# A four-layer transformer kernel on one core: bf16 parts in the third feed-forward, a re-cut first stage, and another order of the program's end

## What was changed

1. The start projects one batch at a time, forms its similarity, and puts fold steps between: (0,0) to (0,3), (1,0) and (1,3) now run in the start, in banks 7 and 6 in turn, the graph's turn in bank 5. `fold(0, 3)` stands ahead of `graph_turn(0)`, `fold(1, 0)` behind it, `fold(1, 3)` behind the first turn. DVE normalises the graph's rows between its rounds. SP issues the first two fold groups first.
2. The ten other fold steps all run in batch 0 of MoE, two in each chunk from c = 3 on. Batches 1 and 2 have none. The first normalisation of latent attention stands in MoE's last chunk.
3. Latent attention's first keys go to bank 7 instead of bank 6, and two ups of the ternary stage stand among its last items.
4. In the ternary stage the ternary weights w1 and w2 are bf16, and the rows are split in three bf16 parts, high (ACT, `high_part`), middle and low (POOL, `parts_of`, three operations on 128x512). An up is now 12 bf16 matmuls of 256 columns. Downs stay fp32 and run two chunks behind. The loop is written out, with three banks for ups and two for the results.
5. The first two `late_scores` stand among the last chunks of the ternary stage. The first queries go from PSUM straight into their masked form on ACT. Two bias additions and one normalisation move from DVE to POOL.
6. In a late round, PE's `job_turn(r)` moves from ahead of the scores' transposes to the end of item p=5, and ACT copies `job_mixed` ahead of the exponents of item p=1.
7. At the end `late_output(7)` comes first (bank 0), then job 7's last steps, and job 8's normalisation moves from POOL to DVE.

```diff
 def biases_before(what, r):
-    order = []
+    order = [("late", 0), ("late", 1)]
...
 def late_fills():
-        if p == 5 and r:
-            order.append((7, "job_turn", r, 0))
         if p == 6 and r:
             order.append((7, "job_down", r, 0))
...
+        if p == 5 and r:
+            order.append((7, "job_turn", r, 0))
         if p == 7:
             order.append((7, "den_turn", r, 0))
-    order += [(7, "den", ROUNDS - 1, 0), (7, "job_mixed", ROUNDS - 1, 0), (7, "job_y", ROUNDS - 1, 0), (7, "y", ROUNDS - 1, 0)]
+    order += [(7, "den", ROUNDS - 1, 0), (0, "y", ROUNDS - 1, 0), (7, "job_mixed", ROUNDS - 1, 0), (2, "job_y", ROUNDS - 1, 0)]
...
+START_FOLDS = [(0, 0), (0, 1), (0, 2), (0, 3), (1, 0), (1, 3)]
+LATER_FOLDS = [(1, 1), (1, 2), (2, 0), (2, 3), (2, 1), (2, 2), (3, 0), (3, 3), (3, 1), (3, 2)]
...
         @block.gpsimd
+            def parts_of(b):
+                bank, value = fill_at("ternary", "turn", b - 1) if b else fill_at("latent", "turn", NB - 1)
+                pool.wait_ge(drained[bank], value)
...
+                pool.tensor_tensor(rest, x, high, ALU.subtract).then_inc(part_split, 1)
+                pool.wait_ge(part_split, 2 * b + 1)
+                pool.tensor_copy(mid, rest).then_inc(part_split, 1)
+                pool.wait_ge(part_split, 2 * b + 2)
+                pool.tensor_tensor(low, rest, mid, ALU.subtract).then_inc(parts_ready, 1)
...
         @block.scalar
+            def high_part(b, bank, value):
+                act.wait_ge(filled[bank], value)
+                act.activation(XB[b % 2][:, 0, :], PS[:, bank, :], ACT.Copy)
...
         @block.tensor
+            for b in range(2):
+                projected(b)
+                similarity(b)
+            projected(2)
+            fold(0, 0)
+            similarity(2)
+            projected(3)
+            fold(0, 1)
+            similarity(3)
+            fold(0, 2)
+            fold(0, 3)
+            pe.wait_ge(first_loaded, 16 * N_FIRST)
             graph_turn(0)
-            fold(0, 3)
+            fold(1, 0)
             turn(1, fill_at("moe", "turn", -1)[1] - 1)
+            fold(1, 3)
...
+            def up1(g):
+                b, k = g // CH1, g % CH1
+                m = min(P, H1 - k * P)
...
+                if k == 0:
+                    pe.wait_ge(parts_ready, b + 1)
+                bank = begin("ternary", "up", b, k)
+                for w in range(2):
+                    for c in range(2):
+                        for part in range(3):
+                            last = mm(PS[0:m, bank, w * S:(w + 1) * S], w12b[:, 2 * w + c, k * P:k * P + m],
+                                      XB[b % 2][:, part, c * S:(c + 1) * S], start=c == 0 and part == 0,
+                                      stop=c == 1 and part == 2)
...
-            late_scores(0)
+            for g in range(2, CHUNKS):
+                b, k = g // CH1, g % CH1
+                if g == CHUNKS - 1:
+                    late_scores(0)
+                    down1(g - 3)
+                up1(g)
+                if g < CHUNKS - 2:
+                    down1(g - 2)
+                if k == 2:
+                    turn(next_no("ternary", b), fill_at("ternary", "turn", b)[1] - 1)
+            down1(CHUNKS - 3)
+            down1(CHUNKS - 2)
...
             late_scores(1)
+            down1(CHUNKS - 1)
...
             denominators(ROUNDS - 1)
+            late_output(ROUNDS - 1)
             job_mixed(ROUNDS - 1)
             job_y(ROUNDS - 1)
-            late_output(ROUNDS - 1)
             job_turn(ROUNDS)
```

More of the change, by code:

```diff
@@ L192, in moe_fills @@
         if b + 1 < NB:
-            order += [("fold", b + 1, k) for k in range(4)] + [("graph", b + 1, 0)]
+            order += [("fold", n, k) for n, k in (LATER_FOLDS if b == 0 else ())] + [("graph", b + 1, 0)]
         else:
@@ L197, in moe_fills, with ternary_fills @@
     return [("moe",) + key for key in order]
+CHUNKS = NB * CH1
+def ternary_fills():
+    order = []
+    for g in range(CHUNKS):
+        order.append((2 + g % 3, "up", g // CH1, g % CH1))
+        if g >= 2 and (g - 2) % CH1 == 0:
+            b = (g - 2) // CH1
+            order += [(5 + b % 2, "y", b, 0), (7, "turn", b, 0)]
+    return order
 def all_fills():
     banks = {k: ["start"] for k in range(8)}
+    for m, (n, k) in enumerate(START_FOLDS):
+        banks[7 - m % 2].append(("begin", "fold", n, k))
+    banks[5].append(("begin", "graph", 0, 0))
     banks[7] += moe_fills()
     for phase in PHASES:
-        if phase in ("latent", "late"):
-            for bank, what, b, k in latent_fills() if phase == "latent" else late_fills():
+        if phase != "moe":
+            for bank, what, b, k in {"latent": latent_fills, "ternary": ternary_fills, "late": late_fills}[phase]():
                 banks[bank].append((phase, what, b, k))
@@ L363, in build @@
         NML, DENL = cut(P, 2, 4), cut(P, 2, 2 * NH)
+        w12b = half(cut, P, 4, H1)
+        XB = [half(cut, P, 3, 2 * S) for _ in range(2)]
         cut = areas(W_g[:, :, :].rearrange("p a b -> p (a b)"), 0)
@@ L434, in build @@
         tanh1_ready = sem("tanh1_ready")
+        part_split, parts_ready = sem("part_split"), sem("parts_ready")
         exp_ready, weighted = sem("exp_ready"), sem("weighted")
         block = ctx.enter_context(nc.Block())
[L438 to L442, removed]
         def next_no(phase, b):
@@ L614, in _ @@
                     masks(r + 1)
-                if r:
+                if r == ROUNDS:
+                    rstd(NORMALISED.index(("job", r)))
+                elif r:
                     kind, of = job(r)
-                    normalise("job", r, of, XN, fill_at("late", *(("job_turn", r - 1) if r > 1 else ("turn", 1))))
+                    normalise("job", r, of, XN, fill_at("late", "job_turn", r - 1) if r > 1 else fill_at("ternary", "turn", NB - 1))
                     if kind == "lora":
@@ L1004, in _ @@
             start(0)
-            for r in range(rounds):
-                graph_round(0, r)
+            graph_round(0, 0)
             dve.wait_ge(gates_ready, 1)
@@ L1015, in _ @@
             stats(0)
-            graph_round(0, rounds)
+            graph_round(0, 1)
+            graph_round(0, 2)
+            graph_norm(0)
+            for r in range(3, rounds + 1):
+                graph_round(0, r)
             graph_mask(0)
-            graph_norm(0)
             graph_add(0)
@@ L1363, in _ @@
             job_weights(ROUNDS - 1)
-            job_output(ROUNDS - 1)
             mixed(ROUNDS - 1)
             stats(NB - 1, NORMALISED.index(("job", ROUNDS)))
+            bank, turned = fill_at("late", "job_turn", ROUNDS - 1)
+            normalise(NORMALISED.index(("job", ROUNDS)), NB - 1, turned, bank)
+            job_output(ROUNDS - 1)
             job_down(ROUNDS)
@@ L1883, in _ @@
                     late_keys(r + 1)
-                if p == 5 and r:
-                    job_turn(r)
                 if p == 6 and r:
@@ L1899, in _ @@
                     late_context(r + 1)
+                if p == 5 and r:
+                    job_turn(r)
                 if p == 7:
```

381 lines of the change are left out of this document (210 added, 171 removed).

## The program it belongs to

```python
x = x + tanh(g_xattn[0]) * graph_attention(ctx, layernorm(x))     # a 256x256 matrix per batch applied to x; top 76 of 256
x = x + tanh(g_ffn[0])   * moe(layernorm(x))                      # 16 experts of 176, top 6, and a shared one
x = x + tanh(g_xattn[1]) * latent_attention(layernorm(x), ctx)    # 16 heads over a 64-wide latent
x = x + tanh(g_ffn[1])   * bitlinear_ffn(layernorm(x))            # the "ternary" stage
x = x + tanh(g_xattn[2]) * grouped_attention(layernorm(x), ctx)   # late rounds r = 0..3
x = x + tanh(g_ffn[2])   * lora_experts(layernorm(x))             # jobs 1..4
x = x + tanh(g_xattn[3]) * causal_attention(layernorm(x), ctx)    # late rounds r = 4..7
x = x + tanh(g_ffn[3])   * adapter_experts(layernorm(x))          # jobs 5..8

def bitlinear_ffn(x):            # q(w): every weight becomes -1, 0 or 1
    hidden = sigmoid(x @ q(w1).T) * (x @ q(w2).T)                 # 256 -> 704
    return hidden @ q(w3).T                                       # 704 -> 256
```

## Baseline

| | us |
|---|---|
| median of 3 runs | 875.55 (875.4 to 877.6) |
| the profiled execution | 877.72 |
| its span, first to last instruction | 875.6 |
| PE busy | 808.7 (92% of the span) |
| DVE busy | 507.1 (58%) |
| ACT busy | 355.4 (41%) |
| POOL busy | 139.6 (16%) |
| mean granted clock of PE | 0.969 |

### One profiled run, no edit

How to read it: one execution, slowest core, us unless ns; L and a number is a source line. 1 busy time by engine, 2 the same in 40 slices (tenths; PEclk the granted TensorE clock), 3 DMA queues, 4 the chain that set the end, 5 groups by cost and what they waited for, 6 DMA issues and landing times.

```text
span 875.6 us, 13499 instructions
## 1 busy us (share of the span) xinstructions
PE 808.7 (92%) x4982; PEld 622.1 (71%) x4982; DVE 507.1 (58%) x1189; ACT 355.4 (41%) x1172; POOL 139.6 (16%) x146
## 2 busy tenths in 40 slices
PE   6799999999999999899997899998999999999973
PEld 3688888888888887677675567885667666666742
DVE  4677657657765534455567642325777664674742
ACT  2211111111111111667664661115887775675730
POOL 0000120000000000000019700001343233232001
PEclk9999999999999999999999999997999999999985
DMA  8970200000011002300000000000000000000000
GB/s 281 375 174 3 82 1 1 1 1 1 1 60 40 0 1 80 104 1 1 1 1 1 1 1 1 1 0 0 2 1 2 1 1 1 1 2 13 5 23 12
DMA packets 16175, 28.02 MB, mean 32 GB/s; under 512 B 3648, under 2 KB 11824, under 8 KB 15856
## 3 DMA queue, kind: packets, MB, share of 16 engines
q1 hardware_dynamic: 16112, 27.19, 9.7%
HBM read 26.13 MB, written 1.05 MB: 31 GB/s over the span
## 4 chain that ended last, share of the span: by engine, by line
PE 80%; DVE 8%; ACT 7%; issue 2%; POOL 1%; DMA 0%; SPq 0%; ACTq 0%; DVEq 0%; POOLq 0%
PE PS L1478 20%; PE PS L1502 10%; PE PS L1707 5%; PE PS L1731 5%; PE PS L1682 5%; PE PS L1567 3%; PE PS L1757 3%; ACT arena L734 3%; PE PS L1672 3%; ACT arena L816 2%; PE PS L1583 2%; DVE arena L1150 2%; PE PS L1611 2%; PE PS L1599 2%; PE PS L1626 2%
## 5 line engine op out<-in xcount | busy, mean ns | idle before, releaser
L656 ACT ACTIVATE arena<-PS 128x256 f32<-128x256 f32 (+3 forms) x192 | 102.1, 559 | 97.9 <-PE PS L1567 39.1
L816 ACT ACTIVATE arena<-PS,W_d 128x256 f32<-128x256 f32 (+1 forms) x256 | 110.6, 449 | 8.7 <-DVE W_d L1216 4.4
L524 POOL TENSOR_TENSOR RS<-MV,eps 128x2 f32<-128x2 f32 x32 | 6.2, 195 | 652.9 <-DVE MV L932 635.8
L1478 PE MATMUL PS<-XT,W_g 128*128 128x256 f32 (+1 forms) x400 | 98.0, 388 | 0.0
L1478 PE MATMUL PS<-XT,W_u 128*128 128x256 f32 (+1 forms) x400 | 95.2, 380 | 0.0
L1502 PE MATMUL PS<-W_d,mlp_tmp 128*128 128x256 f32 (+1 forms) x400 | 94.1, 379 | 0.0
L698 ACT ACTIVATE tanh_g<-PS 128x512 f32<-128x512 f32 x48 | 28.7, 597 | 156.7 <-PE PS L1478 156.7
L1093 DVE TENSOR_TENSOR mlp_tmp<-mlp_tmp,PS 128x512 f32<-128x512 f32 (+1 forms) x52 | 34.7, 667 | 86.3 <-PE PS L1489 86.1
L1478 PEld LDWEIGHTS PS<-XT,W_u 128*128 128x128 f32 (+1 forms) x400 | 76.0, 190 | 11.0
L1478 PEld LDWEIGHTS PS<-XT,W_g 128*128 128x128 f32 (+1 forms) x400 | 74.6, 192 | 10.9 <-issue 1.2
L1502 PEld LDWEIGHTS PS<-W_d,mlp_tmp 128*128 128x128 f32 (+1 forms) x400 | 72.2, 190 | 8.7
(11 more groups left out here) (209 smaller groups left out, 1376.2 us busy)
## 6 DMA issues: line engine op xcount, KB each, us to landing
W_d<-in_w_d SPq DMA_DIRECT2D x1, 3072.0 KB, 10.6
arena<-in_wq SPq DMA_DIRECT2D x4, 512.0 KB, 6.1
arena<-in_wo1T SPq DMA_DIRECT2D x4, 512.0 KB, 7.8
W_g<-in_w_g SPq DMA_DIRECT2D x2, 1024.0 KB, 9.4
W_u<-in_w_u SPq DMA_DIRECT2D x2, 1024.0 KB, 11.3
arena<-in_wkq1T SPq DMA_DIRECT2D x4, 384.0 KB, 6.8
mlp_w<-in_w SPq DMA_DIRECT2D x1, 1408.0 KB, 6.0
W_g<-in_w_g SPq DMA_DIRECT2D x1, 1120.0 KB, 12.2
```

Source lines behind the costliest of these rows:

```text
L656: last = act.activation(dst, src, ACT.Copy)
L816: last = act.activation(PL[:, n % 2, k * S:k * S + w], PS[:, bank + x, i * S:i * S + w], ACT.Exp, bias=NML[:, n % 2, k:k + 1], accum_out=D ...
L1478: last = mm(PS[0:m, k, e * S:(e + 1) * S], w[:, d, f0:f0 + m], XT[p][:, d, :], start=d == 0, stop=d == 1)
```

## Timing with the edit

New time over old: 0.9455, so faster.

The changed kernel takes 828.23 us (826.01 to 830.57, 4 runs) where the kernel before takes 875.57: a ratio of 0.9455, 95% interval 0.9424 to 0.9485, or 47.3 us less. 837 was predicted, with a range of 825 to 853. The profiled execution took 828.94 us, its span is 826.9, 48.7 less than before.

A forecast was written before the change was run, and what follows sets the result against it. PE was taken to bound the kernel nearly everywhere, by work in the ternary stage and by waits and slow clock elsewhere. Seven terms summed to -38.8 us: 838.9 profiled, 837 as a median, range 825 to 853.

The forecast's parts named there:

- Start and MoE: Start to MoE: fold steps moved into the start delay the router by 1.2 us, MoE saves 2.5; net -1.3 us.
- Latent start: Where latent attention starts: waits for MoE's residual and DVE's normalisation go, first queries run faster; -4.0 us.
- Latent end: End of latent attention: the wait ahead of the first up goes, against one more ACT copy; -0.5 us.
- Ternary: Ternary stage: each of 24 ups falls from 1.73 to 1.32 us as 12 bf16 matmuls, splits hidden; -9.8 us.
- Seam: Ternary stage to late rounds: two score waits (4.4 us) go, with 3.0 of 6.8 us of slow clock; -7.4 us.
- Late rounds: Late rounds: three quarters of 10.1 us of PE waits on HWT, WT, W_d and POOL's rows go; -7.5 us.
- Rival A: All parts but the ternary stage: removed waits return a step later, half of 29.0 us lost, 851 us; chance 0.22.
- End: End: attention output ahead of job 7's steps brings job 8's turn from 857.83 to about 849.5; -8.3 us.
- Rival B: Ternary stage: PE rests between short bf16 groups and falls to half pace, 889 us, slower than before; chance 0.04.
- Rival D: Ternary stage: weight loads of 0.190 us set the up at 2.28 us, +23, 860 us; chance 0.06.

The follow-up runs named there:

- `better`: Changed kernel with fold step (0, 3) behind the graph's turn and POOL quantising only after latent attention's last normalisation on DVE; 823.63 us.
- `latent_back`: Changed kernel with latent attention's start undone: first keys wait for bank 6, first statistics and normalisation behind the first maxima on DVE; 832.79 us.
- `end_back`: Changed kernel with round 7's attention output behind job 7's last steps again, all in bank 7, job 8's normalisation still on DVE; 836.35 us.
- `two_parts`: Changed kernel without the low part: an up of the ternary stage is 8 bf16 matmuls in place of 12; 817.54 us.

## Looking back

### Why the prediction was right, and which sizes were off

Every stretch went the way that was forecast, and each undone part brought back its wait, its matmuls or its fold steps. For the third stretch the undone parts sum to 10.3 + 7.9 + 4.3 = 22.5 of 23.7, for the end to 8.7 + 2.3 of 11.0: the gains lie in the parts named and, in these two stretches, nearly add up. The forecast was 9.9 us too small for the span, and 828.23 lies near the lower end of the range, 825. The terms, in the prediction's order:

- *Start and MoE* (-1.3): +1.9 and, without the keys' wait, -3.3; net -1.4. The undone steps cost MoE 2.8 and gave the start 1.1; 2.5 and 1.2 were worked out. The step ahead of the graph's turn was costed at nothing since DVE's rounds were to hide it; `better` shows that it wasn't hidden: without it the graph's turn comes 2.0 earlier. So the net came out right by luck: the start cost 0.7 more than forecast, as the graph's turn comes 0.8 later than before, and MoE gained 0.8 more, of which 0.3 is the two steps and the rest is not traced.
- *Latent start* (-4.0): 4.3 by the undone part from the keys on, 0.9 ahead of them. I had kept half a microsecond for a wait that might come back. Ahead of the first transposes it is 1.21 (at 354.48) where it was 0.84, but 1.21 in `latent_back` too, so this part did not bring it.
- *Latent end* (-0.5): no kernel undid it. The wait of 0.93 ahead of the first up is gone, and 1.2 us of the third stretch are left over for this and all else.
- *Ternary* (-9.8): 10.3 by the undone part from the first up on, 1.31 for an up against 1.32 worked out from one row of two bf16 matmuls. The term was right.
- *Seam* (-7.4): 7.9. The choice of 3.0 out of 6.8 us of half-pace time was low.
- *Late rounds* (-7.5): 11.6, and the mis-sized term of the sum. I took three quarters of the 10.1 us of waits, for fear that ACT would push them elsewhere. 9.6 of them went, and one of 0.8 came. PE's idle time fell by 8.9; the other 2.8 are busy time, slow rows that went with waits, such as the 3.31 at 790.91. I had called the idle time all that better order can give; the prediction's own first paragraph counts the slow rows in other places. Rival A, that the waits come back a step later, came about only in the one wait of 0.8.
- *End* (-8.3): 11.0, the other mis-sized one, with one step wrong. I had PE's own job 7 steps at half pace release the turn at 849.5, 9.2 us behind the denominators. They run at full pace now, 3.3 us from 806.38 on instead of 5.7 (in `end_back`, behind a wait of 2.04, most are slow again); so DVE's normalisation ends last, by 0.79, and the turn comes after 7.9. The other 1.4 of the missing 2.7 lie behind the turn, 16.4 us where 17.8 were left as they stood: the turn and job 8's down take 0.66 and 1.17 us, before 1.11 and 2.15. The bound of -11 for a clock that stays up was this case. The move of the normalisation from POOL, costed at nothing, is worth 2.3. Two signs failed with this step: the turn was to stand about 8 us behind job 7's first transposes and be released by PE; it stands 4.1 behind them and is released by DVE.

The rounds and the end together are 6.8 of the missing 9.9.

Rival B, the ternary stage at half pace, is out: its clock is 1.00 over 58.6 us, though ups go through three banks in turn. By the rule of the Trainium skill named with it ("TensorE: Matmul & The Clock Gate", "A second HAM failure mode: psum-queue depth-cycling") the clock could have swung; here PE had no gap between groups, so the runs do not bear on groups with gaps. Rival D is out by `two_parts`. What the Trainium skill says of transposes (same page, "Part 4: PE-mode transpose") isn't borne out for transposes among other matmuls: the seam has eight transposes to four scores, and holds 1.00 while it is fed and 0.74 when a wait stands ahead of it. No stretch here is transposes alone.

### What to carry to other kernels

A wait on an engine that is otherwise full costs its length and, behind some waits, slow rows: 1.7 us behind 1.91 in one kernel, none behind 1.90 in another. So price a removed wait with a range for these rows, as the profile shows them behind it, and look for the work of the next stage that can stand in the gap. Ask of each such gap which queued instruction on another engine is in the way: here two copies behind four exponents cost 8 us over the rounds. Price short operations from a row of their own kind on the same engine: the copy took half of the 1.27 that stood for it. And read what a part is worth where two profiles of one program agree; MoE as a whole differed by 2.3 us between them, from its third group on by nothing.

### What was not expected of the hardware

The same program at the same place can have either clock. From 44 to 50 us, in the profile of the changed kernel and in that of the same kernel run again (the two rows below), PE is busy for 6.00 of 6.00 us, and gets through 19 matmuls in one and 30 in the other:

```profile
44.00:50.00 6.00, 6.00 (x19) 5.02 (x19) 3.80 (x22) 1.22 (x5) 0.00 (x0) 0.55 1.02 392
```

```profile
44.00:50.00 6.00, 6.00 (x30) 5.33 (x30) 4.41 (x23) 1.62 (x6) 0.00 (x0) 1.00 1.02 390
```

At 0.55 the first eight instructions of the experts take 3.76, at 1.00 1.97. That is 1.8 us of the spread between runs of one kernel (826 to 832). In the first, PE had been at full pace before: the step at 35.34 took 1.75 us, in the second 2.82. Then it waited 2.99 us and its rows were slow; in the second it waited 1.92 and came to full pace at the router (1.26 us at 43.02). Why the first was fast earlier is not settled. In the start the granted clock on the page is not enough: `better` and the kernel before show 1.00 over the first eight instructions of the experts too (from 43.39 and 42.87), and these take 3.65 and 3.76.

POOL's subtraction of two 128x512 operands with one in bf16 takes 1.16 us, its copy to bf16 0.61, less than the 1.27 of the fp32 row of the kernel before. And DVE's normalisation of two 128x256 tiles took 7.24 us beside POOL's quantisation, 0.72 without it.
